# Attention steps taken two at a time, and the score bound beside the last V tile

### Which function is being tuned?

```python
qkv = einsum('btc,oc->bto', x, qkv_w) + qkv_b      # x: 4 x 4096 x 1024, 16 heads of 64
att = softmax(where(causal, q @ k.T / 8, -inf))
x = layernorm(x + (att @ v) @ out_w.T + out_b)
H = gelu((x @ U1) @ V1 + b1)                        # rank 256, width 4096
x = layernorm(x + (H @ U2) @ V2 + b2)
```

### What was edited?

TensorE's loop goes over pairs of steps: scores of both, the filling units of both, values of both, and then the key sums of both, which become a function of their own. The ring of exponentials and their low parts grows from three to four buffers (`rinv` and `d32` share memory to make room, and copies of the key sums wait for the end of the normalisation before). ScalarE and VectorE follow the new order. The three "M" tiles go into the last V tile's course, in the bank that this tile doesn't use, one after each of its first three quarters. The filling units are spread over all 80 steps, not 77.

```diff
+            if t == NB - 1:
+                order += [("M", p, k) for k in range(3)]
+            order.append(("V", p, t))
...
+        if name[0] == "M":
+            b = 1 - k
+        else:
+            b = k
+            k = 1 - k
+        bank[name], before[name], last[b] = 6 + b, last[b], name
...
-        units = 160 + 2 * sum(spread_in(p + 1, t) is not None for t in range(NB))
-        return units * (r + 1) // 77 - units * r // 77 if r < 77 else 1
+        units = 163 + 2 * sum(spread_in(p + 1, t) is not None for t in range(NB))
+        return units * (r + 1) // STEPS - units * r // STEPS
...
 # TensorE, in project: after a quarter k of the last V tile
+                        if t == NB - 1 and ch == CC - 1 and k < 3:
+                            limit(p, k)
+                            yield
...
-        for i in range(ALL):
-            if i % STEPS == 0:
+        for i in range(0, ALL + 2, 2):
+            if i % STEPS == 0 and i < ALL:
                 for _ in fill:
                     pass
                 fill = project(i // STEPS + 1) if i < ALL - STEPS else outproj()
-            scores(i)
-            for _ in range(pulls(i)):
-                next(fill, None)
-            if i >= 2:
+            if i < ALL:
+                scores(i)
+                scores(i + 1)
+                for _ in range(pulls(i) + pulls(i + 1)):
+                    next(fill, None)
+            if i > 0:
                 values(i - 2)
-        values(ALL - 2)
-        values(ALL - 1)
+                values(i - 1)
+                key_sums(i - 2)
+                key_sums(i - 1)
...
 # VectorE
+            if 0 < i <= ALL:
                 low(i - 1)
+            if i - 3 in ENDS:
+                sums(ENDS[i - 3])
             if i < ALL:
                 for _ in range(pulls(i)):
                     next(fill, None)
+                low(i)
+                for _ in range(pulls(i + 1)):
+                    next(fill, None)
+            if i - 1 in ENDS:
+                copy_out(ENDS[i - 1])
...
 # ScalarE
             if i < ALL:
                 exponent(i)
-                for _ in range(pulls(i)):
+                exponent(i + 1)
+                for _ in range(pulls(i) + pulls(i + 1)):
                     next(fill, None)
-            if i - 2 in ENDS:
-                copy_sums(ENDS[i - 2])
+            if i - 1 in ENDS:
+                copy_sums(ENDS[i - 1])
```

More of the change, by code:

```diff
@@ L40, in _tile_order @@
                 order.append(("B", n))
-            order += [("Q", p, t), ("V", p, t)]
-        order += [("M", p, k) for k in range(3)]
+            order.append(("Q", p, t))
+            if t == NB - 1:
+                order += [("M", p, k) for k in range(3)]
+            order.append(("V", p, t))
     order.append(("B", 27))
@@ L63, with _tile_banks @@
 TILE = {name: i for i, name in enumerate(_tile_order())}
+def _tile_banks():
+    bank, before, last, k = {}, {}, [None, None], 0
+    for name in _tile_order():
+        if name[0] == "M":
[4 more added lines that the diff above has]
+        bank[name], before[name], last[b] = 6 + b, last[b], name
+    return bank, before
+BANK, BEFORE = _tile_banks()
 HIGH = {name: i for i, name in enumerate(n for n in _tile_order() if n[0] in "KQVTP")}
@@ L179, in _build @@
     even = Pair(c)
-    LATE = 69632
+    LATE = 67584
     c = Cut(LATE)
@@ L184, in _build @@
     pair = [even, odd]
-    at_flat = c.take32(3072)
-    plo = c.take(3072).rearrange("p (a h n) -> p a h n", h=2, n=512)
+    at_flat = c.take32(4096)
+    plo = c.take(4096).rearrange("p (a h n) -> p a h n", h=2, n=512)
     o32 = c.take32(512)
@@ L189, in _build @@
     den = c.take(1024)
-    rinv = c.take32(512)
+    rinv = d32
     ath = [c.take(1024).rearrange("p (s n) -> p s n", s=2) for _ in range(2)]
@@ L265, in bank_of @@
     def bank_of(name):
-        return pb[6 + TILE[name] % 2]
+        return pb[BANK[name]]
     def sync_program(e):
@@ L334, in load_xo @@
             e.dma_start(out=xo[:, ti % 2, :], in_=d_xo[128 * ti:128 * ti + 128, :]).then_inc(d_xow[ti % 2], 16)
-        e.wait_ge(v_ev, TILE["M", 7, 2] + 1)
+        e.wait_ge(v_ev, TILE["V", 7, 7] + 1)
         e.wait_ge(d_pst, 16 * 28)
@@ L397, in tile @@
         def tile(name):
-            i = TILE[name]
-            if i >= 2:
-                e.wait_ge(v_ev, i - 1)
-            return pb[6 + i % 2]
+            if BEFORE[name] is not None:
+                e.wait_ge(v_ev, TILE[BEFORE[name]] + 1)
+            return pb[BANK[name]]
         def spread(n):
@@ L457, in project, with limit @@
                             yield
[L458 to L469, removed]
+                        if t == NB - 1 and ch == CC - 1 and k < 3:
+                            limit(p, k)
+                            yield
+        def limit(p, k):
+            bank = tile(("M", p, k))
+            if k == 0:
+                e.wait_ge(v_sq, NB * p + NB)
+                last = squares(bank)
+            elif k == 1:
+                e.wait_ge(v_mx, p + 1)
+                last = e.matmul(bank[0:1, 0:96], smx16[:, 0:1], ident16[:, 0:96], start=True, stop=True)
+            else:
+                e.wait_ge(p_mm, p + 1)
+                last = e.matmul(bank[:, 0:1], ones16[0:1, :], mneg16[0:1, p:p + 1], start=True, stop=True)
+            last.then_inc(t_tile, 1)
         def scores(i):
@@ L494, in values @@
             first, end = cc == 0, cc == 8 * g + 7
-            ph, pl = phi[:, i % 3], plo[:, i % 3]
+            ph, pl = phi[:, i % 4], plo[:, i % 4]
             e.wait_ge(a_exp, i + 1)
@@ L508, in values, with key_sums @@
                 e.matmul(pb[4][hp, o:512], kv.vh[:, cc, hp], pl[:, h, o:512], start=False, stop=end)
+        def key_sums(i):
+            p, g, cc = step_of(i)
+            o, first, end = qoff(g, cc), cc == 0, cc == 8 * g + 7
+            ph, pl = phi[:, i % 4], plo[:, i % 4]
             for k, part in enumerate((ph[:, 0], pl[:, 0], ph[:, 1], pl[:, 1])):
@@ L690, in project @@
         def project(p):
-            nonlocal n_own
             kv, norm = pair[p % 2], iter(())
@@ L727, in project @@
                         e.tensor_tensor(psthl[:, 1], pst32, psthl[:, 0], ALU.subtract).then_inc(v_pr, 1)
+                    if t == NB - 1 and k in (2, 4, 6):
+                        limit(p, k // 2 - 1)
+                        yield
                     if k == 7:
@@ L733, in project, with limit @@
                     yield
[L734 to L746, removed]
+        def limit(p, k):
+            bank = bank_of(("M", p, k))
+            e.wait_ge(t_tile, TILE["M", p, k] + 1)
+            if k == 0:
+                bound(p, NB - 1).then_inc(v_ev, 1)
+                e.wait_ge(v_ev, TILE["M", p, 0] + 1)
+                e.tensor_reduce(smx16[0:96, 0:1], smax[0:96, :], AX.X, ALU.max).then_inc(v_mx, 1)
+            elif k == 1:
+                e.reduce_max(mrow[:, 0:1], bank[0:1, 0:64], axis=AX.X)
+                e.reduce_max(mrow[:, 1:2], bank[0:1, 64:96], axis=AX.X).then_inc(v_ev, 1)
+            else:
+                e.tensor_copy(mneg[:, p:p + 1], bank[:, 0:1]).then_inc(v_ev, 1)
         def low(i):
@@ L751, in low @@
             e.wait_ge(a_exp, i + 1)
-            e.tensor_tensor(plo[:, i % 3, :, o:512], at[:, i % 3, :, o:512], phi[:, i % 3, :, o:512],
+            e.tensor_tensor(plo[:, i % 4, :, o:512], at[:, i % 4, :, o:512], phi[:, i % 4, :, o:512],
                             ALU.subtract).then_inc(v_lo, 1)
@@ L873, in vector_program @@
                 next(fill, None)
-        for i in range(ALL + 3):
+        for i in range(0, ALL + 4, 2):
             if i % STEPS == 0 and i < ALL:
@@ L878, in vector_program @@
                 fill = project(i // STEPS + 1) if i < ALL - STEPS else outproj()
-            if 1 <= i <= ALL:
+            if 0 < i <= ALL:
                 low(i - 1)
+            if i - 3 in ENDS:
+                sums(ENDS[i - 3])
             if i < ALL:
@@ L883, in vector_program @@
                     next(fill, None)
-            if i - 2 in ENDS:
-                copy_out(ENDS[i - 2])
-            if i - 3 in ENDS:
-                sums(ENDS[i - 3])
+                low(i)
[3 more added lines that the diff above has]
+                copy_out(ENDS[i - 1])
         for m in range(4 * FC + 1):
@@ L958, in project @@
                     yield
-            for _ in range(3):
-                yield
         def exponent(i):
@@ L967, in exponent @@
             e.wait_ge(t_qk, i + 1)
-            if i >= 3:
-                e.wait_ge(t_av, i - 2)
-            e.activation(out=at[:, i % 3, :, o:512], in_=ps[:, 2 * par:2 * par + 2, o:512], func=AF.Exp,
+            if i >= 4:
+                e.wait_ge(t_av, i - 3)
+            e.activation(out=at[:, i % 4, :, o:512], in_=ps[:, 2 * par:2 * par + 2, o:512], func=AF.Exp,
                          bias=mneg[:, p:p + 1], scale=0.125).then_inc(a_exp, 1)
@@ L975, in copy_sums @@
             if n > 0:
-                e.wait_ge(v_den, n)
```

(3 more changed lines are left out.)

### What did one profiled run look like?

How to read it: one execution, slowest core, us unless ns; L and a number is a source line. 1 busy time by engine, 2 the same in 40 slices (tenths; PEclk the granted TensorE clock), 3 DMA queues, 4 the chain that set the end, 5 groups by cost and what they waited for, 6 DMA issues and landing times.

```text
span 2752.4 us, 57190 instructions; the slowest of 8 cores (2743.6 to 2752.4 us)
## 1 busy us (share of the span) xinstructions
PE 2635.8 (96%) x23184; PEld 1278.6 (46%) x23184; DVE 1395.1 (51%) x1801; ACT 973.2 (35%) x1142; POOL 166.5 (6%) x254
## 2 busy tenths in 40 slices
PE   5999999999999999999999999999989889899997
PEld 4754445444444544454444444544333334344443
DVE  3545546555564655455555645554655454333333
ACT  3334333343343343343433433333323232222222
POOL 0000000000000000000000000000222231101101
PEclk9999999999999999999999999999989999999999
DMA  9823222223223233222232222231411123101112
GB/s 280 283 105 109 96 101 85 82 87 114 97 82 104 78 101 116 100 85 82 82 112 105 82 81 78 94 112 45 167 66 47 43 79 117 62 10 52 46 47 77
DMA packets 44750, 260.66 MB, mean 95 GB/s; under 512 B 4816, under 2 KB 4816, under 8 KB 34256
## 3 DMA queue, kind: packets, MB, share of 16 engines
q1 hardware_dynamic: 44496, 257.00, 27.0%
HBM read 201.40 MB, written 55.57 MB: 93 GB/s over the span
## 4 chain that ended last, share of the span: by engine, by line
PE 92%; DVE 3%; issue 2%; DMA 1%; ACT 1%; POOL 1%; SPq 0%; DVEq 0%; POOLq 0%; ACTq 0%
PE pb L393 19%; PE pb L395 17%; PE pb L394 17%; PE pb L484 15%; PE pb L504 11%; PE pb L511 7%; PE pb L508 4%; PE pb L488 1%; DMA arena<-x_blk 1%; PE pb L411 0%; DVE arena L752 0%; DVE arena L782 0%; DVE arena L823 0%; PE pb L406 0%; DVE bnst L784 0%
## 5 line engine op out<-in xcount | busy, mean ns | idle before, releaser
L393 PE MATMUL pb<-arena 128*128 128x128 bf16 (+2 forms) x3968 | 1044.4, 287 | 51.0 <-DVE arena L654 17.7
L970 ACT ACTIVATE arena<-pb,mneg 128x1024 f32<-128x1024 f32 (+7 forms) x640 | 617.0, 964 | 1216.0 <-PE pb L484 728.5
L394 PE MATMUL pb<-arena 128*128 128x128 bf16 (+2 forms) x3968 | 1039.4, 285 | 0.0
L395 PE MATMUL pb<-arena 128*128 128x128 bf16 (+2 forms) x3968 | 1039.0, 285 | 0.0
L752 DVE TENSOR_TENSOR arena<-arena 128x1024 bf16<-128x1024 f32 (+7 forms) x640 | 667.3, 1047 | 405.1 <-ACT arena L970 404.7
L393 PEld LDWEIGHTS pb<-arena 128*128 128x128 bf16 x3968 | 388.5, 98 | 343.9 <-issue 202.4
L395 PEld LDWEIGHTS pb<-arena 128*128 128x128 bf16 x3968 | 388.7, 98 | 182.6 <-issue 7.2
L484 PE MATMUL pb<-arena 64*128 64x512 bf16 (+7 forms) x3840 | 460.3, 346 | 0.0
L394 PEld LDWEIGHTS pb<-arena 128*128 128x128 bf16 x3968 | 389.4, 98 | 141.2 <-issue 4.5
L504 PE MATMUL pb<-arena 128*64 128x512 bf16 (+7 forms) x2560 | 362.7, 362 | 3.6 <-DVE arena L759 2.2
L511 PE MATMUL pb<-arena,ones 128*32 128x512 bf16 (+7 forms) x2560 | 238.7, 360 | 0.0
(11 more groups left out here) (78 smaller groups left out, 1236.5 us busy)
## 6 DMA issues: line engine op xcount, KB each, us to landing
arena<-x_scr SPq DMA_DIRECT2D x56, 2048.0 KB, 9.1
arena<-x_blk SPq DMA_DIRECT2D x16, 1024.0 KB, 16.7
x_scr<-arena SPq DMA_DIRECT2D x8, 2048.0 KB, 11.1
arena<-w_post SPq DMA_DIRECT2D x28, 512.0 KB, 6.1
w_scr<-arena SPq DMA_DIRECT2D x28, 512.0 KB, 2.9
arena<-qkv_wP SPq DMA_DIRECT2D x24, 512.0 KB, 12.2
arena<-x_own SPq DMA_DIRECT2D x16, 512.0 KB, 3.4
arena<-w_scr SPq DMA_DIRECT2D x4, 2048.0 KB, 18.1
```

The source lines that it names most:

```text
L393: e.matmul(out, lh, rh, start=start, stop=False)
L394: e.matmul(out, lh, rl, start=False, stop=False)
L395: return e.matmul(out, ll, rh, start=False, stop=stop)
L970: e.activation(out=at[:, i % 3, :, o:512], in_=ps[:, 2 * par:2 * par + 2, o:512], func=AF.Exp, bias=mneg[:, p:p + 1], scale=0.125).then_in ...
```

### How long did it take before?

| | us |
|---|---|
| median of 3 runs | 2820.14 |
| lowest and highest | 2752.41, 2857.9 |
| profiled execution, its own time | 2754.0 |
| span of the profiled core | 2752.4 |

### What was expected?

TensorE was taken to bound the kernel through all 640 attention steps. The sum was 2752 - 108 (shape changes) - 15 (bound's stops) + 15 (new waits) = 2644 us; the forecast was put slightly higher, 2655 us, range 2610 to 2730.

### Did it help?

Faster: a run takes 3.9% less time than it did.

| | before, us | after, us |
|---|---|---|
| median of 5 runs | 2752.41 | 2645.12 |
| lowest | 2750.81 | 2644.1 |
| span of the profiled core | 2752.4 | 2642.5 |

The ratio is 0.9613, 95% interval 0.9594 to 0.9632: faster by 3.9%, 107 us.

The account below looks back on a forecast made before the run.

Parts of the forecast that it names:

- changes of shape: TensorE's attention steps: four tile-shape changes cost 0.43 us per step, paid once per pair; saves 13.5 us per head pair, 108 us.
- slack: Rival in the experiments: gain from deeper ring and later-wanted results; old order under 2690 us, key sums put back 2645 us.
- the strongest way to a worse time: Filling tiles wait for evictions in most step pairs, some 0.4 us each; 320 pairs give back 128 us, near 2750 us.
- The diagonal steps: 32 diagonal steps per head pair: mask matmul between scores puts one change back per pair; 0.2 us for 16 pairs, 3.2 us.
- the new place of the bound: Inside the last V tile: covers TensorE's 1.4 us stop at each boundary; with first pair and slow matmuls, saves 15 us.
- What was given back: Q tiles after a reciprocal tile, and output projection: a dozen or so waits of 1 to 2 us, 15 us lost.
- this step up: Likeliest time put at 2655 us, above the summed 2644, because earlier measured times lay at or above the profiled one.

### Why was the prediction right?

**The main cause.** TensorE pays about 0.1 us each time the shape of its tiles changes, and the changed kernel makes it change shape half as often in the full steps and three quarters as often in the diagonal ones. The prediction read the distances between starts of matmuls in one step: 0.43 us over four changes (filling work, values, key sums, scores). In the changed kernel the four cost 0.45 us, once for two steps. It put this at 108 us. With only the old order put back on TensorE and ScalarE, the kernel took 2740.46 us instead of 2645.12, 95 us more. The old order also changes waits: it has none of the 13.6 us in front of Q tiles and 5.4 us less in the output projection, but 3.2 us more in front of the first scores of a head pair. So the changes of shape themselves are worth about 95 + 13.6 + 5.4 - 3.2 = 111 us.

**One price in three experiments.** Over the five head pairs between the second and the seventh bound, the length, the waits and the stretches at the lower clock in the traces give the price of one change. The changed kernel takes 238.8 us a head pair there, at a granted clock of 1.00; a stretch at 0.5 is counted at half its length.

| compared with the changed kernel | us a head pair | waits, less its own | lower clock | changes of shape | us each |
|---|---|---|---|---|---|
| old order on TensorE and ScalarE | 251.7 | -1.4 | 0 | 128 more | (12.9 + 1.4) / 128 = 0.11 |
| key sums behind their own values | 249.3 | -0.2 | 1.7 | 80 more | (10.5 + 0.2 - 1.7) / 80 = 0.11 |
| masks of a pair together | 236.6 | +0.5 | 0.7 | 32 fewer | (2.2 + 0.5 + 0.7) / 32 = 0.11 |

The trace of the third kernel lacks 194 matmul records, and rows that show a wait only because the matmul before has no record are left out.

The Trainium skill, TensorEngine Tiling (Array Packing), section Key Properties, says that changing the tiling mode, not merely the tile, drains TensorE. These runs agree, and put 0.11 us on it here. Values of the next step, which alternate between the same two tiles, follow at a plain pass, 0.21 us.

**The rivals fell.** One was slack: a ring of four and results that are wanted later. It would have kept most of the gain with the old order, and all of it with the key sums put back behind their own values. The two kernels lost 95 and 76 us. The other, which the prediction named as the strongest way to a worse time, was that filling tiles wait for their evictions in most of the 320 pairs, some 0.4 us each. In front of Q tiles there were 6 waits, not some 300.

**The diagonal steps.** The prediction said that the full-height mask matmul between two scores gives back one change per pair, and took 0.2 us as what is left for each of 16 pairs. The mask gives back two changes, scores to mask and mask to scores, and 0.2 us is the right size for two, not for one. In the changed kernel scores to mask is 0.59 us where the passes make 0.48, and mask to scores 0.17 for about 0.065, so about 0.105 for each; 0.45 less 0.21 leaves some 0.24 us. Moving both masks behind both scores brought the kernel to 2623.15 us.

**The bound.** The prediction sized the new place of the bound at 15 us and expected TensorE's stops to be covered. They were: the stops of 14.3 us fell to 0.8. It missed that the first scores of a head pair now need the last V tile's eviction, which brought 5.9 us of new waits, and 9.1 us with the old order of steps. With the old order the new place, together with the ring, gave 10.7 us. In pairs the place is worth 26 us (2671 against 2645), since the old place would then cost 22.6 us of stops and more time at the lower clock. So the parts don't simply add: the new place without the pairs gave 10.7 us, the pairs without the new place 80, both together 107.

**What was given back.** The prediction allowed 15 us, a dozen or so waits of 1 to 2 us, for tiles that want a bank while ScalarE is at two exponentials. In front of Q tiles there were 6, of up to 2.3 us, 13.6 us together: only the reciprocal tile whose K ends at the start of a filling block meets it, one of four in a head pair. The output projection's waits rose by 5.5 us (from 30.5 + 2.8 + 11.3 + 1.2 = 45.8 to 31.9 + 3.6 + 13.4 + 2.4 = 51.3). That is 19 us, 4 more than allowed.

**The total.** The sum came to 2644 us, and 2645.12 was measured. That it came so close is partly luck: 111 us for the shapes and 19 us of new waits, against 108 and 15, miss by 3 and 4 us in opposite ways, and the bound's 15 us is met by what the other two leave of the 107 (107 - 111 + 19), though its parts were not those foreseen. The prediction named 2655, because the measured times seemed to lie above the profiled one; eight later runs of the kernel before have a median of 2751.16 us, below the profiled span of 2752.4, so this step up was not needed.

### What carries over to other kernels?

Where TensorE is full and alternates between tile shapes, read the starts of its matmuls at every change against the pass of the same width: that distance times the number of changes is what grouping can give, at the price of one more buffer. Count too what a full-height matmul inside a group puts back, and look for evictions that two exponentials in a row now hold up. A serial chain of small tiles should go into running work before the steps are grouped, since grouping takes away what covered it.

### What did the runs show of the hardware?

A full-height mask matmul is followed by full-height filling work in 0.07 us (1084.14 to 1084.21), its own two short passes: no price is paid where the shape stays, although tile, bank and operands change.

In the kernel before, a stop of 1.44 us for the bound was followed by 3.4 us at half clock. Such a stop, the first scores behind it (six matmuls of 512 columns in 1.46 us, where 0.82 is usual) and the window:

```profile
1410.59 0.16 PE L468 MATMUL pb<-mneg,ones 1*128 1x1 bf16 x1 [1.44 <-POOL mneg L1093]
...
1411.44 1.46 PE L484 MATMUL pb<-arena 64*128 64x512 bf16 x6
```

```profile
1411.40:1414.50 3.10, 3.10 (x16) 0.96 (x13) 0.01 (x1) 1.11 (x1) 0.00 (x0) 0.52 0.40 164
```

After the times of each engine come the granted clock, 0.52, the lower of TensorE's two levels (1.2 of 2.4 GHz) for nearly all of the window, and the share and rate of the DMA engines. So a short stop can cost more than its own length. Seven of the eight stops for the bound were followed by such a stretch, of 3.4 us (6.8 us behind the seventh); behind the fifth, at 1158.9 us, the granted clock stayed at 1.00. The changed kernel, without these stops, had 1.00 from 58.5 to 1618 us.

The stop alone doesn't decide it. A wait of 2.23 us in front of a Q tile left the clock at 1.00 in the changed kernel (420 to 430 us). In the kernel with the key sums behind their own values, the same wait of 2.23 us was followed by 3.4 us at about 0.50 in each of the five middle head pairs.
